# Three bf16 parts of a row factor leave SBUF in one transfer of 1200-byte rows in place of three of 400-byte rows, with the order tables written anew

## The chip, the cores and the metric

One Trainium2 chip, all 8 of its cores. Each core takes 8 of the 64 samples and runs the same program; nothing is exchanged between cores. The time is the device time of the slowest core, in microseconds.

## What is computed

A sample x is 128 channels by T*V = 1600 positions. It is group-normalised, goes through a preactivated attention-like layer, and is added to the result:

```
xn = group_norm(x, 32 groups)
w  = Wa @ xn + ba                                   # 128 x 1600
q  = w*w / max(cumsum(w*w), 1e-12) + denom_bias     # 8 heads of 16 channels
Pi = softmax over positions of (sum of q over a head * temp)
dots = cumsum(w*w*Pi) / (cumsum(Pi) + 1e-8)
y  = Wp @ (-(w*Pi) / (1 + dots)) + bp + xn
out = x + relu(y)
```

## The kernel before, in words

Samples n = 0 to 7 are pipelined by hand. Every engine has its own table in `ORDER`, a list of steps such as `wide.3.0` (step, sample, half or quarter), and executes the steps in exactly that order; a step waits on semaphores for what it reads. So where a step stands in a table decides what stands behind it.

The steps of one sample, with the lines of the profile:

- DVE `stats` (L847, L850), TensorE `mean`, `var` (L442, L481, L482) and ScalarE `devsq`, `rstd` make the normalisation, which goes into the weights (`wa_scaled`).
- TensorE `wide` (L502) is Wa @ x by halves into `w_unit`. ScalarE squares it into g (`sq`, L667) and keeps it in w (`cw`, L673). DVE `cum` (L866) is the running sum, ScalarE `lnc`, `expc` and DVE `ratio` (L874) turn it into q.
- TensorE `heads` (L519) sums q over the heads into `head_ps`, a tile of 128 rows by 100 positions (a row is a sixteenth of the positions of one head). DVE `max` (L879) and TensorE `rowmax` (L527) find the maximum; ScalarE `exph` (L693) makes the row factor e = Pi without its divisor. TensorE `sums`, DVE `d` (L898), ScalarE `lnd` and DVE `lnu` (L909) make the second row factor u.
- GpSimd splits each factor into three bf16 parts that add up to it (`erest`, `elo` at L805, L810; `urest`, `ulo` at L815, L820), in a tile of 128 x 3 x 100 f32 words of which the upper halves are used. Samples 0 and 7 (`DIRECT`) multiply the parts straight with a selection matrix (L553, 12 matmuls a quarter). Samples 1 to 6 go through memory: the parts are written to a `bounce` buffer in HBM (`oute`, `outu`, L390, L409) and read back as a stack of 96 rows (`stacke`, `stacku`, L396, L415), so that 4 matmuls a quarter do (`erow`, `urow`, L542).
- DVE `a` (L917) and `scan` (L927) are the second running sum, ScalarE `lng`, `expg` (L714, L722) its reciprocal, GpSimd `y` (L825) the product with w.
- TensorE `resp` (L609) and `proj` (L618) make the residual and Wp @ y in quarters. For samples 0 to 5 ScalarE takes the relu (`relu`, L741) and GpSimd adds x (`addx`, L830); for samples 6 and 7 one DVE operation does both (`final`, L943). `y.7.3` is done by DVE (L935).
- SP issues every transfer from its own table, in order: the loads, then `oute`, `stacke`, `outu`, `stacku`, and the stores `store.0` to `store.6` (L425, 800 KB each) and `storeh.7.0` to `storeh.7.3` (L429, 200 KB each). `store.n` for n up to 5 waits for `addx.n.1`, `store.6` for `final.6.3`.

The write and the read of one factor, before:

```python
sp.dma_start(bounce[0, n % 2, p].rearrange("r j c -> j r c"), parts_e[n % 2][:, p, :]).then_inc(e_out[n], 16)
sp.wait_ge(e_out[n], 16 * PARTS)
sp.dma_start(stack_e[n % 2][:, :, :], bounce[0, n % 2].rearrange("p r j c -> (p r) j c")).then_inc(e_stacked[n], 16)
```

`fill` (L442 on zeros, 128x504) are matmuls whose result nobody reads; `fill.2.1` issues two of them into `out_unit`.

## Time and profile before

| | us |
|---|---|
| median of 3 runs | 152.08 (151.91 to 152.32) |
| the profiled execution, its own time | 152.34 |
| its span on the slowest core, core 1 | 150.8 |
| spans of the eight cores | 147.6 to 150.8 |
| busy on core 1: TensorE / DVE / ScalarE / GpSimd | 126.7 / 121.3 / 102.7 / 82.2 |

The span runs from the first to the last instruction of a core; the 1.5 us between 150.8 and 152.34 lie around it and belong to no step. An engine's busy time is a sum over the whole span; it does not say in which stretch that engine is the one waited for.

### The profile page before, as it was taken

To read this page: it belongs to the slowest core of one execution; us is meant where nothing else is said; L and a number is where in the kernel's file an instruction comes from. 1 tells how busy PE (TensorE), PEld (TensorE's weight loads), DVE (VectorE), ACT (ScalarE), POOL (GpSimd) and SP (SyncE) were. 2 spreads that over 40 slices of the span, in tenths; PEclk is the share of its full clock that TensorE was granted. 3 is DMA by queue.
4 is the path that set the end of the run, shared out by engine and by line. 5 is a ranking of instruction groups with operands and counts; after the bars stand their busy time and mean duration, and the time that the engine had idled before them with its cause. 6 is when DMAs were issued, how large, how long until landed. Compare 5 with 4: busy or idle time off the path is not lost.

```text
span 150.8 us, 3441 instructions; the slowest of 8 cores (147.6 to 150.8 us)
## 1 busy us (share of the span) xinstructions
PE 126.7 (84%) x973; PEld 82.8 (55%) x973; DVE 121.3 (80%) x157; ACT 102.7 (68%) x167; POOL 82.2 (54%) x106
## 2 busy tenths in 40 slices
PE   5158786986699799976998999998999999999950
PEld 2043643654577596743765647646656665667620
DVE  0337878899969998979999999999978879499540
ACT  3002539858969757999989999999875786715400
POOL 0000392120750135631699699679979699995900
PEclk9999999999959857999999999999999999999999
DMA  3999999100000012003211421431443259150096
GB/s 84 235 311 290 327 357 324 58 7 0 2 0 4 0 41 58 15 17 78 59 29 29 98 53 43 98 74 47 183 128 69 65 208 421 68 215 7 20 406 228
DMA packets 9826, 17.94 MB, mean 119 GB/s; under 512 B 5488, under 2 KB 7536, under 8 KB 9808
## 3 DMA queue, kind: packets, MB, share of 16 engines
...
## 4 chain that ended last, share of the span: by engine, by line
PE 52%; DVE 16%; issue 14%; ACT 9%; DMA 4%; DVEq 1%; ACTq 0%; SPq 0%
PE w_unit L502 13%; PE out_unit L609 10%; PE out_unit L618 10%; DVE g L927 5%; PE scan_unit L553 5%; DMA x<-in_x 4%; PE scan_unit L542 3%; DVE cum L866 3%; PE out_unit L442 2%; PE head_ps L519 2%; DVE bn L847 2%; ACT g L667 2%; DVE cum L874 2%; ACT cum L682 2%; PE head_ps L442 1%
## 5 line engine op out<-in xcount | busy, mean ns | idle before, releaser
L502 PE MATMUL w_unit<-x,wa_scaled 128*128 128x512 f32 (+1 forms) x64 | 31.9, 631 | 5.3 <-ACT w L673 3.7
L825 POOL TENSOR_TENSOR w<-w,r 128x800 f32<-128x800 f32 (+1 forms) x17 | 31.7, 1867 | 6.7 <-ACT r L722 6.7
L609 PE MATMUL out_unit<-x,residual 128*128 128x400 f32 x64 | 27.4, 514 | 0.0
L618 PE MATMUL out_unit<-w,wp_neg 128*128 128x400 f32 x64 | 26.7, 511 | 0.2 <-POOL w L825 0.2
L502 PEld LDWEIGHTS w_unit<-x,wa_scaled 128*128 128x128 f32 x64 | 13.4, 230 | 17.6 <-issue 17.2
L847 DVE BATCH_NORM_STATS2 bn<-x 128x6 f32<-128x400 f32 x32 | 16.1, 563 | 8.4 <-DMA x<-in_x 8.3
L830 POOL TENSOR_TENSOR w<-w,x 128x800 f32<-128x800 f32 x12 | 22.6, 1884 | 0.1
L714 ACT ACTIVATE scan_unit<-g,s_chan 128x800 f32<-128x800 f32 (+1 forms) x18 | 15.5, 860 | 5.8 <-DVE g L927 5.0
L667 ACT ACTIVATE g<-w_unit,bias_w 128x800 f32<-128x800 f32 x16 | 14.8, 925 | 6.2 <-PE w_unit L502 6.0
L722 ACT ACTIVATE r<-scan_unit 128x800 f32<-128x800 f32 (+1 forms) x18 | 13.8, 766 | 7.5 <-PE scan_unit L553 5.4
L927 DVE TENSOR_TENSOR_SCAN g<-g,spare_ps 128x800 f32<-128x800 f32 (+1 forms) x10 | 16.2, 1623 | 1.0 <-DVE g L917 0.9
L673 ACT ACTIVATE w<-w_unit,bias_w 128x800 f32<-128x800 f32 x16 | 14.9, 930 | 1.8 <-PE w_unit L502 1.8
L741 ACT ACTIVATE w<-out_unit,bias_o 128x400 f32<-128x400 f32 x24 | 14.1, 591 | 2.6 <-PE out_unit L618 2.6
L866 DVE TENSOR_TENSOR_SCAN cum<-g,cum,spare_ps 128x800 f32<-128x800 f32 x8 | 15.0, 1878 | 0.8 <-ACT g L667 0.8
L866 DVE TENSOR_TENSOR_SCAN cum<-g,spare_ps 128x800 f32<-128x800 f32 x8 | 14.5, 1812 | 1.1 <-ACT g L667 1.1
L874 DVE SCALAR_TENSOR_TENSOR cum<-cum,g 128x1600 f32<-128x1600 f32 (+2 forms) x10 | 14.7, 1475 | 0.8 <-ACT cum L682 0.8
L618 PEld LDWEIGHTS out_unit<-w,wp_neg 128*128 128x128 f32 x64 | 11.2, 190 | 6.7 <-issue 0.8
L927 DVE TENSOR_TENSOR_SCAN g<-g,s_chan,spare_ps 128x800 f32<-128x800 f32 (+1 forms) x8 | 14.2, 1773 | 0.5 <-DVE g L917 0.5
L678 ACT ACTIVATE cum<-cum,ln_floor 128x1600 f32<-128x1600 f32 (+2 forms) x10 | 13.7, 1372 | 0.2 <-DVE cum L866 0.2
L609 PEld LDWEIGHTS out_unit<-x,residual 128*128 128x128 f32 x64 | 10.7, 190 | 4.7 <-issue 1.4
L682 ACT ACTIVATE cum<-cum 128x1600 f32<-128x1600 f32 (+2 forms) x10 | 12.7, 1271 | 0.1
L917 DVE SCALAR_TENSOR_TENSOR g<-g,scan_unit 128x800 f32<-128x800 f32 x10 | 9.7, 973 | 1.3 <-PE scan_unit L553 1.2
...
## 6 DMA issues: line engine op xcount, KB each, us to landing
...
```

The costliest lines, as they stand in the source:

```text
L502: mm = nc.tensor.matmul(w_unit[:, lo:hi], wa_scaled[n][:, :], xt[n][:, h * HALF + lo:h * HALF + hi], start=True, stop=True)
L609: nc.tensor.matmul(z_at(n, c)[:, lo:hi], residual[n][:, :], xt[n][:, at + lo:at + hi], start=True, stop=False, skip_group_check=True)
L618: mm = nc.tensor.matmul(z_at(n, c)[:, lo:hi], wp_neg[:, :], wt[n][:, at + lo:at + hi], start=False, stop=True, skip_group_check=True)
L667: act.activation(half(gt[n], h), w_unit[:, 0:HALF], ACT.Square, bias=bias_w[:, n:n + 1]).then_inc(wsq_done, 1)
L682: act.activation(cut(cum[n], h), cut(cum[n], h), ACT.Exp, scale=-1.0).then_inc(rcum_done, halves(h))
L714: act.activation(in_unit(scan_unit, n, c), by_quarter(gt[n], n, c), ACT.Ln, scale=s_chan[:, n, 0:1]).then_inc(lng_done, 1)
L825: pool.tensor_tensor(chunk(wt[n], n, c), chunk(wt[n], n, c), chunk(rt[n], n, c), ALU.mult).then_inc(y_pool, 1)
L830: pool.tensor_tensor(chunk(wt[n], n, c), chunk(wt[n], n, c), chunk(xt[n], n, c), ALU.add).then_inc(x_added, 1)
L847: piece = dve.bn_stats(bn[:, n, q, :], xt[n][:, q * QUARTER:(q + 1) * QUARTER])
L866: dve.tensor_tensor_scan(half(cum[n], h), half(gt[n], h), unused(HALF) if n in CUM_BESIDE_PSUM else half(gt[n], h), cum[n][:, HALF - 1:HAL ...
L874: dve.scalar_tensor_tensor(out=cut(cum[n], h), in0=cut(cum[n], h), scalar=RATIO_MAX, in1=cut(gt[n], h), op0=ALU.min, op1=ALU.mult).then_in ...
L927: dve.tensor_tensor_scan(gt[n][:, lo:hi], gt[n][:, lo:hi], unused(hi - lo) if n in SCAN_BESIDE_PSUM else gt[n][:, lo:hi], gt[n][:, lo - 1: ...
```

## The change

In the diff, `e` stands for both factors; `u` is changed alike. The three writes of a factor become one, which waits for the last part; the bounce buffer is laid out by the 128 rows of the tile, and the read picks the 96 stack rows from it as four pieces of 400 bytes each. The host writes the selection weights in the order (row, part) instead of (part, row).

```diff
-            def e_part_out(n, p):
-                if p == 0:
-                    sp.wait_ge(e_done, n + 1)
-                elif p == 1:
-                    sp.wait_ge(e_rest_done, n + 1)
-                else:
-                    sp.wait_ge(e_lo_done, n + 1)
...
-                sp.dma_start(bounce[0, n % 2, p].rearrange("r j c -> j r c"), parts_e[n % 2][:, p, :]).then_inc(e_out[n], 16)
+            def e_parts_out(n):
+                sp.wait_ge(e_lo_done, n + 1)
...
+                sp.dma_start(bounce[0, n % 2], parts_e[n % 2][:, :, :]).then_inc(e_out[n], 16)
             def e_stack(n):
-                sp.wait_ge(e_out[n], 16 * PARTS)
+                sp.wait_ge(e_out[n], 16)
                 wait_spread_before(sp, n, e_spread)
-                sp.dma_start(stack_e[n % 2][:, :, :], bounce[0, n % 2].rearrange("p r j c -> (p r) j c")).then_inc(e_stacked[n], 16)
+                sp.dma_start(stack_e[n % 2][:, :, :], bounce[0, n % 2].rearrange("(j r) p c -> (r p) j c", j=4)).then_inc(e_stacked[n], 16)
-    bounce = nc.dram_tensor("bounce", (2, 2, PARTS, ROWS, 4, SIX), f32, kind="Internal").ap()
+    bounce = nc.dram_tensor("bounce", (2, 2, C, PARTS, SIX), f32, kind="Internal").ap()
-    sel = np.ascontiguousarray(np.tile(pick.transpose(2, 1, 0), (PARTS, 1, 1)))
+    sel = np.ascontiguousarray(np.repeat(pick.transpose(2, 1, 0), PARTS, axis=0))
```

All five order tables are new. Of GpSimd's and SP's the last lines, by steps:

```diff
-        addx.1.1 erest.5 elo.5 y.3.0 urest.5 y.3.1 addx.2.0 ulo.5 erest.6 minus.6 elo.6 addx.2.1 y.4.0 y.4.1
-        urest.6 addx.3.0 ulo.6 y.5.0 addx.3.1 minus.7 erest.7 y.5.1 addx.4.0 elo.7 y.6.0 addx.4.1 y.6.1
-        urest.7 ulo.7 addx.5.0 y.7.0 y.7.1 addx.5.1 y.7.2
+        ulo.4 resid.7 addx.2.0 urest.5 ulo.5 y.3.0 minus.6 y.3.1 erest.6 addx.2.1 elo.6 y.4.0 urest.6 y.4.1
+        ulo.6 addx.3.0 addx.3.1 y.5.0 addx.4.0 y.5.1 addx.4.1 erest.7 elo.7 minus.7 y.6.0 addx.5.0 urest.7
+        ulo.7 y.6.1 addx.5.1 y.7.0 y.7.1 y.7.2
...
+        oute.1 stacke.1 outu.1 stacku.1 oute.2 stacke.2 outu.2 stacku.2 oute.3 outu.3 oute.4 stacke.3
+        stacku.3 stacke.4 outu.5 outu.4 oute.5 stacku.4 stacke.5 stacku.5 store.0 store.1 oute.6 outu.6
+        stacke.6 store.2 stacku.6 store.3 store.4 store.5 store.6 storeh.7.0 storeh.7.1 storeh.7.2
+        storeh.7.3
```

A choice to take statistics on ScalarE is added to the code (`STATS_ON_ACT`), with an empty list, so it issues nothing.

**TensorE, the first normalisation (sample 0), from the first matmul to the first `wide`.** The 128x504 rows are the fills, L442 on mean_var is `mean.0`, L481 and L482 are `var.0`, L502 is `wide.0.0`. Before:

```order
L442 MATMUL spare_ps<-zeros 128x504 x4
L442 MATMUL out_unit<-mean_var,early 128x1 x2
L481 MATMUL out_unit<-mean_var,early 128x1
L482 MATMUL out_unit<-dev_sq,early 128x1
L442 MATMUL out_unit<-zeros 128x504 x2
L502 MATMUL w_unit<-x0,wa_scaled0 128x512
```

After:

```order
L433 MATMUL out_unit<-zeros 128x504 x4
L433 MATMUL out_unit<-mean_var,early 128x1 x2
L433 MATMUL out_unit<-zeros 128x504 x2
L474 MATMUL out_unit<-mean_var,early 128x1
L475 MATMUL out_unit<-dev_sq,early 128x1
L495 MATMUL w_unit<-x0,wa_scaled0 128x512
```

Two fills have moved from behind `var.0` to ahead of it.

**DVE, samples 3, 5, 6 and 7, up to the u factor of sample 5 and the maximum of sample 6.** L917 is `a`, L927 `scan` (of sample 3, in g3), cum3 is the running sum of sample 7 and cum2<-cum2,g1 the `ratio` of sample 6, D is `d.5`, parts_u1 is `lnu.5`, qmax is `max.6`. Before:

```order
L866 SCALAR_TENSOR_TENSOR cum3<-g2,spare_ps 128x800
L927 SCALAR_TENSOR_TENSOR g3<-g3,spare_ps 128x800
L898 SCALAR_TENSOR_TENSOR D<-parts_e1,head_ps 128x100
L874 SCALAR_TENSOR_TENSOR cum2<-cum2,g1 128x1600
L909 SCALAR_TENSOR_TENSOR parts_u1<-D,minus_ebias,head_ps 128x100
L866 SCALAR_TENSOR_TENSOR cum3<-g2,cum3,spare_ps 128x800
L879 TENSOR_REDUCE qmax<-head_ps 128x1
```

After:

```order
L895 SCALAR_TENSOR_TENSOR cum2<-cum2,g1 128x1600
L919 SCALAR_TENSOR_TENSOR D<-parts_e1,head_ps 128x100
L948 SCALAR_TENSOR_TENSOR g3<-g3,spare_ps 128x800
L930 SCALAR_TENSOR_TENSOR parts_u1<-D,minus_ebias,head_ps 128x100
L887 SCALAR_TENSOR_TENSOR cum3<-g2,spare_ps 128x800
L900 TENSOR_REDUCE qmax<-head_ps 128x1
L887 SCALAR_TENSOR_TENSOR cum3<-g2,cum3,spare_ps 128x800
```

The first half of sample 7's running sum now stands behind `lnu.5`, and the second half behind `max.6`.

**GpSimd, from `y.6.0` to the end.** L825 is `y`, L830 is `addx`, L815 and L820 split u of sample 7. Before:

```order
L825 TENSOR_TENSOR w6<-w6,r0 128x800
L830 TENSOR_TENSOR w4<-w4,x4 128x800
L825 TENSOR_TENSOR w6<-w6,r0 128x800
L815 TENSOR_TENSOR parts_u1<-parts_u1 128x100
L820 TENSOR_TENSOR parts_u1<-parts_u1 128x100
L830 TENSOR_TENSOR w5<-w5,x5 128x800
L825 TENSOR_TENSOR w7<-w7,r1 128x400 x2
L830 TENSOR_TENSOR w5<-w5,x5 128x800
L825 TENSOR_TENSOR w7<-w7,r1 128x400
```

After:

```order
L845 TENSOR_TENSOR w6<-w6,r0 128x800
L850 TENSOR_TENSOR w5<-w5,x5 128x800
L835 TENSOR_TENSOR parts_u1<-parts_u1 128x100
L840 TENSOR_TENSOR parts_u1<-parts_u1 128x100
L845 TENSOR_TENSOR w6<-w6,r0 128x800
L850 TENSOR_TENSOR w5<-w5,x5 128x800
L845 TENSOR_TENSOR w7<-w7,r1 128x400 x3
```

`addx.4.1` has moved ahead of `y.6.0`, and `addx.5.1` ahead of `y.7.0` and `y.7.1`.

## Rows read from the trace of the kernel before

**Rows 1.** The page, its head and its line of busy times.

```profile
span 150.8 us, 3441 instructions; the slowest of 8 cores (147.6 to 150.8 us)
PE 126.7 (84%) x973; PEld 82.8 (55%) x973; DVE 121.3 (80%) x157; ACT 102.7 (68%) x167; POOL 82.2 (54%) x106
```

**Rows 2.** Busy time by stretches, core 1: us, five engines, clock, DMA share, GB/s.

```profile
60.00:80.00 20.00, 17.66 (x162) 11.40 (x158) 18.74 (x20) 19.01 (x30) 11.61 (x16) 1.00 0.17 41
80.00:104.00 24.00, 22.77 (x222) 14.51 (x221) 23.68 (x27) 23.29 (x36) 20.18 (x22) 1.00 0.27 64
104.00:144.00 40.00, 39.59 (x313) 25.67 (x314) 32.09 (x38) 25.08 (x45) 34.32 (x29) 1.00 0.39 140
```

**Rows 3.** Span and mean granted TensorE clock of two cores.

```profile
core 0: 148.5 us, clock 0.981
core 1: 150.8 us, clock 0.965
```

**Rows 4.** Timeline of the end: start us, us, engine, line, operation, [idle before].

```profile
121.70 21.44 SPq L425 DMA_DIRECT2D out<-w  x6
...
136.90 1.04 POOL L825 TENSOR_TENSOR w<-w,r 128x400 f32<-128x400 f32 x1 [0.25 <-ACT r L722]
...
140.39 1.88 POOL L830 TENSOR_TENSOR w<-w,x 128x800 f32<-128x800 f32 x1
...
142.22 1.04 POOL L825 TENSOR_TENSOR w<-w,r 128x400 f32<-128x400 f32 x1
...
143.23 4.54 SPq L429 DMA_DIRECT2D out<-w  x4
...
143.74 1.51 PE L618 MATMUL out_unit<-w,wp_neg 128*128 128x400 f32 x4
144.68 1.31 DVE L943 SCALAR_TENSOR_TENSOR w<-out_unit,bias_o,x 128x400 f32<-128x400 f32 x2 [0.84 <-PE out_unit L618]
```

**Rows 5.** Busy time by stretches at the end, columns as in rows 2.

```profile
140.00:142.00 2.00, 2.00 (x11) 1.06 (x10) 0.81 (x2) 1.02 (x2) 2.00 (x2) 1.00 0.00 0
...
146.00:148.00 2.00, 0.00 (x0) 0.00 (x0) 0.00 (x0) 0.00 (x0) 0.00 (x0) 1.00 0.97 381
```

**Rows 6.** The tile `out`: its last group of issues (ns each), and landings.

```profile
L429 SPq DMA_DIRECT2D out<-w x4: 894/1074/1224, 143.2 to 146.8; - x4
...
DMA to landing us min/median/max: 3.7/5.2/6.2
```

**Rows 7.** Timeline of the start, TensorE, columns as in rows 4.

```profile
8.98 0.98 PE L442 MATMUL out_unit<-mean_var,early 128*128 128x1 f32 x4 [4.67 <-DVE mean_var L850]
...
10.38 0.56 PE L481 MATMUL out_unit<-mean_var,early 128*128 128x1 f32 x2 [0.42 <-ACT dev_sq L638]
...
11.23 1.00 PE L442 MATMUL out_unit<-zeros 128*128 128x504 bf16 x2
```

**Rows 8.** Timeline around the u factor of sample 5, columns as in rows 4.

```profile
95.90 1.82 DVE L866 TENSOR_TENSOR_SCAN cum<-g,spare_ps 128x800 f32<-128x800 f32 x1
...
101.45 0.32 DVE L909 SCALAR_TENSOR_TENSOR parts_u<-D,minus_ebias,head_ps 128x100 f32<-128x100 f32 x1
...
102.13 0.89 PE L519 MATMUL head_ps<-cum,headw 128*32 128x100 f32 x32 [0.42 <-DVE parts_u L909]
```

**Rows 9.** The tile `bounce` (issues, ns each, landings of the reads), and timeline rows.

```profile
L390 SPq DMA_DIRECT2D bounce<-parts_e x18: 506/511/653, 52.2 to 111.1; - x18
DMA to landing us min/median/max: 2.2/2.3/4.9
97.42 0.51 SPq L409 DMA_DIRECT2D bounce<-parts_u  x1
100.18 0.31 SPq L415 DMA_DIRECT2D stack_u<-bounce  x1
118.11 0.36 POOL L820 TENSOR_TENSOR parts_u<-parts_u 128x100 f32<-128x100 f32 x1
121.75 0.53 PE L542 MATMUL w_unit<-stack_e,sel 96*128 96x100 bf16 x8
```

More of the change, by code:

```diff
@@ L39 @@
 OUT_QUARTERED = [0, 1, 2, 3, 4, 5, 6, 7]
+STATS_ON_ACT = []
 E_FROM = 5
@@ L51 @@
     "PE": """
-        fill.2.1 fill.2 fill.2 mean.0 var.0 fill.2.1 wide.0.0 bias.0 mean.1 var.1 wide.0.1 bias.1 wide.1.0
-        mean.2 fill.2.1 var.2 wide.1.1 bias.2 heads.0 wide.2.0 mean.3 rowmax.0 wide.2.1 var.3 sums.0 bias.3
-        wide.3.0 erow.0.0 heads.1 wide.3.1 erow.0.1 rowmax.1 mean.4 var.4 wide.4.0 sums.1 urow.0.0 bias.4
-        wide.4.1 urow.0.1 heads.2 wide.5.0 erow.1.0 rowmax.2 resp.0.0 proj.0.0 resp.0.1 erow.1.1 wide.5.1
-        sums.2 proj.0.1 resp.0.2 heads.3 urow.1.0 proj.0.2 rowmax.3 wide.6.0 resp.0.3 urow.1.1 sums.3
@@ L62 @@
-        proj.4.1 rowmax.7 urow.5.0 resp.4.2 resp.4.3 proj.4.2 proj.4.3 urow.5.1 erow.6.0 resp.5.0 proj.5.0
-        sums.7 resp.5.1 erow.6.1 proj.5.1 resp.5.2 urow.6.0 proj.5.2 resp.5.3 proj.5.3 resp.6.0 urow.6.1
-        erow.7.0 resp.6.1 proj.6.0 proj.6.1 erow.7.1 erow.7.2 resp.6.2 proj.6.2 urow.7.0 resp.6.3 proj.6.3
-        erow.7.3 urow.7.1 resp.7.0 urow.7.2 proj.7.0 resp.7.1 proj.7.1 urow.7.3 resp.7.2 resp.7.3 proj.7.2
-        proj.7.3
+        fill.2 fill.2.1 fill.2.1 mean.0 fill.2.1 var.0 wide.0.0 bias.0 mean.1 var.1 wide.0.1 bias.1 mean.2
@@ new lines @@
+        wide.1.0 var.2 fill.2.1 wide.1.1 bias.2 heads.0 wide.2.0 mean.3 rowmax.0 wide.2.1 var.3 sums.0
+        wide.3.0 erow.0.0 bias.3 wide.3.1 heads.1 erow.0.1 mean.4 rowmax.1 wide.4.0 var.4 sums.1 urow.0.0
+        bias.4 wide.4.1 urow.0.1 heads.2 wide.5.0 erow.1.0 rowmax.2 resp.0.0 proj.0.0 resp.0.1 proj.0.1
+        erow.1.1 sums.2 resp.0.2 proj.0.2 wide.5.1 urow.1.0 heads.3 resp.0.3 proj.0.3 rowmax.3 wide.6.0
+        urow.1.1 resp.1.0 sums.3 erow.2.0 proj.1.0 resp.1.1 proj.1.1 erow.2.1 heads.4 wide.6.1 resp.1.3
@@ new lines @@
+        rowmax.4 resp.1.2 proj.1.2 urow.2.0 sums.4 wide.7.0 proj.1.3 urow.2.1 heads.5 erow.3.0 resp.2.1
+        rowmax.5 resp.2.0 erow.3.1 proj.2.0 proj.2.1 wide.7.1 sums.5 resp.2.2 resp.2.3 urow.3.0 proj.2.2
+        proj.2.3 heads.6 urow.3.1 rowmax.6 resp.3.1 erow.4.0 resp.3.0 proj.3.0 erow.4.1 proj.3.1 sums.6
+        resp.3.2 resp.3.3 urow.4.0 proj.3.2 proj.3.3 urow.4.1 erow.5.0 resp.4.0 proj.4.0 erow.5.1 resp.4.1
+        resp.4.2 proj.4.1 urow.5.0 proj.4.2 heads.7 resp.4.3 urow.5.1 erow.6.0 proj.4.3 rowmax.7 resp.5.0
@@ L335, in conv_preact @@
         RES_ON_ACT = [n for n in range(N) if n not in RES_ON_PE]
+        STATS_ON_DVE = [n for n in range(N) if n not in STATS_ON_ACT]
         DMA_SAMPLES = [n for n in range(N) if n not in DIRECT]
@@ L359, in wait_dma_before @@
             if earlier:
-                engine.wait_ge(done[earlier[-1]], 16 * PARTS)
+                engine.wait_ge(done[earlier[-1]], 16)
         def wait_spread_before(engine, n, done):
@@ L429, in store_chunk @@
                 sp.dma_start(chunk(out_v[n], n, c), chunk(wt[n], n, c)).then_inc(stored, 16)
-            steps = {"oute": e_part_out, "stacke": e_stack, "outu": u_part_out, "stacku": u_stack, "store": store,
+            steps = {"oute": e_parts_out, "stacke": e_stack, "outu": u_parts_out, "stacku": u_stack, "store": store,
                      "storeh": store_chunk}
```

128 lines of the change are left out of this document (71 added, 57 removed).

## The prediction

> **What bounds the kernel now.** I read the page's head first, then the cores, then busy time by stretches, then the timeline of the stretches that looked tight. The head [rows 1] names core 1 as the slowest, 150.8 us, with TensorE busy for 126.7 us and DVE for 121.3: two engines near their limit, so the stretches decide. From 60 to 104 us DVE is busy for 18.74 of 20 and 23.68 of 24 us, while TensorE has 2.34 and 1.23 us free [rows 2]: DVE sets the pace. From 104 to 144 us TensorE is busy for 39.59 of 40 us and DVE for only 32.09 [rows 2]: TensorE sets the pace, and its in-order table is worked off without a gap. The change of hands shows at 102.13 us, where `heads.6` starts after 0.42 us of waiting for DVE's `lnu.5` [rows 8].
>
> The last 5 us are a third regime. The last compute is DVE's pair of `final` operations, which ends at 144.68 + 1.31 = 145.99 us [rows 4], and yet the span ends at 150.8. Between 140 and 142 us the DMA engines move nothing, and between 146 and 148 they are busy for 0.97 of the time at 381 GB/s, with every compute engine silent [rows 5]. The reason is SP's queue: `store.5` waits for `addx.5.1`, which GpSimd runs at 140.39 + 1.88 = 142.27 us [rows 4], and `store.6` and the four pieces of sample 7 stand behind it. So 800 + 800 + 4 x 200 KB = 2.4 MB leave from 142.3 us on; at 381 GB/s that is 6.3 us, to about 148.9 us, and the last of them is issued only at 146.8 us and takes at least 3.7 us to land [rows 6], which is 150.5 us. Stores bound the last 4.8 us, and not the arithmetic.
>
> The profiled execution took 152.34 us around its span of 150.8; the median of the runs is 152.08. My sum is of differences, so I take it off the median.
>
> **The transfers themselves.** Removed are 36 issues of 0.51 us each [rows 9], 18.4 us of SP's queue; 12 issues are added, with no row of their shape, bounded by the 0.31 us of a stack read and the 0.65 us of the slowest write [rows 9], so 4 to 8 us. SP waits for the factors anyway, and the freed 10 to 14 us lie beside its waits: nothing. The one write waits for the third part, but so did the read before, which needed all three. A lone write of 50 KB took from 97.42 us to the issue of its read at 100.18, so 2.76 us [rows 9]. The read lands 2.2 to 2.4 us later at best, 4.9 at worst [rows 9]. The smallest cover that I find in the new order is for `erow.6.0`. `stacke.6` now stands behind `outu.6`, which needs `ulo.6`; that ended at 118.47 us [rows 9] and now has `addx.3.0` (1.88 us) behind it instead of ahead, so it ends near 116.6. The read is issued at about 117.1 and lands at 119.4. TensorE came to `erow.6.0` at 121.75 us [rows 9] and comes about 0.9 us earlier now, as `proj.4.3` and `rowmax.7` moved behind it: 120.8. Cover: 1.4 us. Term: 0, bounded by a gain of 0.2 and by the loss of the third rival.
>
> The read is now 384 pieces of 400 bytes in place of 96 of 1600, while the write has 128 of 1200 in place of 384 of 400. The Trainium skill, DMA: Bandwidth & Descriptors, section Specifications, gives 512 B as the least transfer for line rate and says that below it the DMA engines read, modify and write. By it the writes gain and the reads lose, which speaks against this side of the change; the sum would stay the same as long as the cover above lasts, and what it would be without that is the third rival. No row of the kernel before has a 400-byte read, so the trace neither bears it out nor denies it.
>
> **The end of the stores.** `addx.5.1` moves ahead of `y.7.0`. It takes the place in time in which `y.7.0` began, 136.90 us [rows 4], or a little ahead of it where GpSimd has free time, so it ends between 137 and 138.8 us instead of at 142.27. `store.5` leaves at about 138 us, when the DMA engines are idle [rows 5], and `store.6` follows on `final.6.3`, near 139; 1.6 MB at 381 GB/s are gone by 143. So `storeh.7.3` is issued right after `final.7.3`, at 146.1 us instead of 146.8, and finds empty DMA engines. Its landing then is between 2.2 us (the quickest stack read) and 3.7 us (the quickest store before) [rows 6, 9]; I take 2.8, the lone write's 2.76, since it too is a write to HBM and of the like number of rows. Landing at 148.9, the span's end 0.3 us behind as before, 149.2 us: **-1.6 us**, bounds -0.7 and -2.2.
>
> **GpSimd's load ahead of that.** The 1.88 us of `addx.5.1` now stand ahead of `y.7.0`, which started at 136.90 us after only 0.25 us of waiting [rows 4]. GpSimd was busy for 34.32 of 40 us after 104 us [rows 2], so 5.7 us of its time are free, and most of the 1.88 us can fall into them. `y.7.0` then starts between 136.9 and 138.8 us. TensorE needs its result, 1.04 us later, for `proj.7.0`. From that step on the new order has 7 products (two take 1.51 us [rows 4], so 0.75 each) and two spreads (0.53 us each by the nearest row [rows 9]), 6.3 us in all; with TensorE's end at 143.74 + 1.51 = 145.2 us [rows 4] it gets there at about 138.9. A `y.7.0` that starts later than 137.9 us is waited for. In the other direction `y.7.2` no longer waits for `addx.5.1`. Bounds 0 and +1.9; I take **+0.3 us**, near the free end, because of the 5.7 us.
>
> **The start.** The two fills take 1.00 us [rows 7] and now stand between `mean.0`, which ends at 9.96 us, and `var.0`, which started at 10.38: `var.0` can start at 10.97, 0.6 us later, and everything of the normalisation of sample 0 with it. Before, the fills stood where TensorE waited for the weights anyway. DVE has 1.26 us free from 60 to 80 us [rows 2], so something may be taken back by the time TensorE is the bound. Bounds 0 and +1.0 (the fills whole); I take **+0.5 us**.
>
> **The change of hands.** DVE now does `lnu.5` before the first half of sample 7's running sum (1.82 us [rows 8]). `lnu.5` came at 101.45 us and `heads.6` waited for it. It could come up to 1.8 us earlier, and TensorE, which had 1.23 us free from 80 to 104 us [rows 2], would start on its last backlog earlier. Against it: that running sum must still be made before `a.4.0`, which comes later, and GpSimd now holds `y.3.0` back until `lnu.5` is there. Bounds -1.8 and +1.0; I take **-0.6 us**, half of the 1.23.
>
> **Sum:** 0 - 1.6 + 0.3 + 0.5 - 0.6 = -1.4 us, so 152.08 - 1.4 = 150.7 us.
>
> **The rivals.**
>
> First, GpSimd becomes the bound of the end (slower). If it comes to `y.7.0` with no free time used up, `addx.5.1` holds `y.7.0` back by 1.9 us, `proj.7.0` and all behind it follow; the point is 137.9 us, as above, if TensorE's other waits don't shift it. With the start's +0.5 and no gain at the change of hands: -1.6 + 1.9 + 0.5 = +0.8, 152.9 us. For it: 34.32 us of work in 40 [rows 2]. Against it: the 5.7 us left. Chance 0.15.
>
> Second, the middle gives more. Core 0 ends 2.3 us before core 1, with a mean granted clock of 0.981 against 0.965 [rows 3]; the clock is at one of two levels, 2.4 and 1.2 GHz, so a mean lower by 0.016 over 150 us is 4.8 us more at the lower one, or 2.4 us of work at full speed, about the 2.3 us between the two spans. The order of TensorE's work in the stretch where this falls is new. If the slowest core then runs like core 0, or the change of hands gives its 1.8 us, the time is 1.2 to 2.3 us less again: 148.4 to 149.5, say 149.1 us. Chance 0.15. The opposite, more time at the lower clock on the worst core, is a part of the upper end of the range.
>
> Third, the short reads are slow. If each read lands 4.9 us after its issue, the longest that the trace shows [rows 9], instead of 2.3, the cover of 1.4 us at `erow.6.0` is used up and TensorE waits 1.2 us in its full stretch: 151.9 us. Chance 0.06. This is what the 512 B of the Trainium skill's page DMA: Bandwidth & Descriptors (Specifications) would do here.
>
> Fourth, the stores do not part: `store.5` comes early but something else holds `store.6` or the pieces, so that the end stays as it is and the other terms sum to +0.2: 152.3 us, no change. Against it: nothing but `final.6.3` is in front of `store.6`. Chance 0.09.
>
> **How the numbers follow.** The forecast holds 0.55. A measurement of this kernel can tell about 0.3%, 0.46 us, from no change. Faster: 0.51 of the forecast's 0.55 (its terms within their bounds seldom sum to more than -0.5), 0.15 of the second, 0.03 of the third, together 0.69. Within 0.3%: 0.04 of the forecast, 0.03 of the third, 0.07 of the fourth: 0.14. Slower: 0.15 of the first, 0.02 of the fourth: 0.17. The forecast's own range is 149.6 to 151.6 us. To hold 8 in 10 it reaches down to the second rival and up over the fourth: 148.9 to 152.4 us, which leaves out the first.
>
> **What would show it.** Right: `addx.5.1` ends before 139 us, the DMA engines are at work between 138 and 143 us, `storeh.7.3` is issued within 0.2 us of the last `final` and the span ends about 3 us after it instead of 4.8. `var.0` starts near 11.0 us. `erow` never waits for a stack. Wrong: `proj.7.0` waits for GpSimd; a gap on TensorE before `erow.6.0`; a last `final` well off 146 us, which would put the error into the start, the change of hands or the clock; or stores that are still queued when the last `final` ends.

## The result, and the profile after

The changed kernel takes 152.93 us (median of 18 runs, against 152.1 of 18 runs of the kernel before on the same chip): ratio 1.0047, 95% interval 1.0024 to 1.0069. Either kernel has a slower state, which some of its runs fall into; the ratio is that of the other runs. The changed kernel is slower, by 0.7 us, and the prediction of 150.7 us was wrong. The profiled execution took 152.24 us, as good as the 152.34 of the one before, and it is a quick one: its cores need 148.9 us in the mean, against 149.5 in the mean of the runs behind the ratio. So its trace does not show the loss as a sum; it shows two large terms that cancel.

The page's head, which answers to [rows 1]; the slowest core is now core 0:

```profile
span 150.7 us, 3393 instructions; the slowest of 8 cores (146.9 to 150.7 us)
PE 127.0 (84%) x973; PEld 81.6 (54%) x973; DVE 123.5 (82%) x157; ACT 102.9 (68%) x167; POOL 81.9 (54%) x106
```

The instructions are fewer by 48, and DVE, with the same 157 operations, is busy for 2.2 us more. Busy time by stretches, core 0, columns as in [rows 2]:

```profile
60.00:80.00 20.00, 18.34 (x126) 11.32 (x125) 19.43 (x22) 18.52 (x28) 11.07 (x13) 0.95 0.21 56
80.00:104.00 24.00, 23.35 (x216) 14.90 (x216) 22.57 (x24) 21.50 (x33) 19.37 (x22) 0.97 0.14 33
104.00:144.00 40.00, 37.09 (x310) 23.30 (x309) 32.36 (x37) 26.44 (x46) 32.42 (x28) 1.00 0.51 175
140.00:142.00 2.00, 2.00 (x7) 1.14 (x6) 2.00 (x3) 1.08 (x3) 1.65 (x2) 1.00 0.74 307
```

From 140 to 142 us the DMA engines now move 307 GB/s where they moved nothing [rows 5], but from 104 to 144 us TensorE has 2.91 us free where it had 0.41 [rows 2].

**What was gained.** The end, core 0, in the timeline:

```profile
137.75 1.89 POOL L850 TENSOR_TENSOR w<-w,x 128x800 f32<-128x800 f32 x1
139.59 1.03 POOL L845 TENSOR_TENSOR w<-w,r 128x400 f32<-128x400 f32 x1
139.71 2.79 SPq L416 DMA_DIRECT2D out<-w  x2
...
143.43 5.44 SPq L420 DMA_DIRECT2D out<-w  x4
...
147.83 0.63 DVE L964 SCALAR_TENSOR_TENSOR w<-out_unit,bias_o,x 128x400 f32<-128x400 f32 x1 [0.71 <-PE out_unit L611]
```

The first row is `addx.5.1`, ahead of `y.7.0`. `store.5` leaves right behind it, at 139.71 us. The tile `out`, its last issues and all landings:

```profile
L420 SPq DMA_DIRECT2D out<-w x4: 332/332/333, 143.4 to 148.5; - x4
...
DMA to landing us min/median/max: 1.9/3.4/7.4
```

The four issues take 0.33 us each, not 0.89 to 1.22, and the quickest landing is 1.9 us, not 3.7 [rows 6]. The last `final` ends at 147.83 + 0.63 = 148.46 us, the span 2.25 us later. On all cores this is 2.25 to 2.32 us, before it was 4.8 to 5.0: 2.6 us gained.

**What was lost.** The last `final` itself comes later: 148.46 us instead of 145.99 on the slowest cores, a mean over the eight of 146.6 instead of 144.2. To see where, I took two marks on DVE that both kernels pass with the same work between them: the second running sums of samples 0 and 4 (`scan.0.0`, `scan.4.0`). Means over the eight cores, and in brackets the least and the most:

| stretch, us | before | after |
|---|---|---|
| start to `scan.0.0` | 47.9 | 47.8 |
| `scan.0.0` to `scan.4.0` | 55.7 (54.8 to 56.9) | 57.8 (56.4 to 58.4) |
| `scan.4.0` to the end of the last `final` | 40.6 (40.4 to 40.8) | 41.0 (40.7 six times, 42.1 on cores 0 and 2) |
| from there to the span's end | 4.9 | 2.3 |

So DVE needs 2.1 us more for the same operations, and cores 0 and 2 need 1.4 more behind that. Group by group the operations of DVE in that stretch have the same mean length in both kernels to within 5%, with one exception (219 ns before, 473 after on core 0): `ebias`, the exponential's bias, which handles one element per partition. The timeline of core 1 around sample 3's:

```profile
71.89 1.88 POOL L845 TENSOR_TENSOR w<-w,r 128x800 f32<-128x800 f32 x1 [0.75 <-ACT r L726]
...
72.45 1.34 DVE L910 SCALAR_TENSOR_TENSOR ebias<-top,c_row 128x1 f32<-128x1 f32 x1
...
73.95 0.19 POOL L778 TENSOR_SCALAR minus_ebias<-ebias 128x1 f32<-128x1 f32 x1 [0.18 <-DVE ebias L910]
```

The GpSimd operation is `y.1.0`; it ends at 73.77 us, and `ebias.3` on DVE, begun in its middle, ends at 73.79. In the kernel before, core 0, the same step found GpSimd idle (waiting for it):

```profile
73.23 0.22 DVE L889 SCALAR_TENSOR_TENSOR ebias<-top,c_row 128x1 f32<-128x1 f32 x1
73.37 1.82 DVE L874 SCALAR_TENSOR_TENSOR cum<-cum,g 128x1600 f32<-128x1600 f32 x1
73.62 1.62 POOL L774 TENSOR_SCALAR minus_ebias<-ebias 128x1 f32<-128x1 f32 x1 [1.51 <-DVE ebias L889]
```

There it is GpSimd's one-element `minus` that takes 1.62 us instead of 0.19, up to the end of DVE's `ratio` (75.19 us), which costs nobody anything. Cores 0 and 2 of the changed kernel have a second such meeting of the two engines, at `ebias.7` (core 0):

```profile
126.80 1.88 POOL L850 TENSOR_TENSOR w<-w,x 128x800 f32<-128x800 f32 x1
126.81 1.88 DVE L910 SCALAR_TENSOR_TENSOR ebias<-top,c_row 128x1 f32<-128x1 f32 x1
```

On the other six cores `ebias.7` takes 0.21 to 0.24 us. In the kernel before it met GpSimd too, for 1.1 to 1.8 us on all cores, but there DVE had idle time behind it, and the tail was the same 40.6 us from `scan.4.0`. The Trainium skill, SBUF — State Buffer, section Who interferes with whom, says that a DVE instruction with two inputs in SBUF contends with a GpSimd instruction that reads SBUF, because its second input comes through a read interface that the two share, and that the order of issue decides which of them blocks. `ebias` reads `top` and `c_row`, both in SBUF, and the traces agree: begun second, the one-element operation ends 0.02 us after its neighbour. DVE's running sums and maxima, whose second operand lies in PSUM or is missing, keep their length beside GpSimd (`scan` has means of 1875 and 1870 ns before, 1875 and 1869 after).

**The clock in that stretch.** The means over the cores hide a second thing, TensorE's clock. Cores whose granted clock stayed at 1.00 (2.4 GHz) from 46 us to `scan.4.0` need 54.8 to 55.0 us for DVE's stretch before (cores 0, 2, 3 and 4) and 56.4 after (core 3 alone): 1.6 us more. Before, the other four cores have 3.4 or 6.9 us at 0.50 (1.2 GHz) between 49.8 and 58.4 us, and need 55.8 to 56.9. After, six cores have 3.4 us at 0.50 between 52.9 and 58.0 us, and six (all but 3 and 4) have another 3.4 us at 0.50, which begins between 75.9 and 78.1 us; no core had that before. Core 1 has only the second one and needs 57.5 us, 1.1 more than core 3. Busy time by stretches, core 1 of the changed kernel, and then core 1 of `e12_minus_first` (below), which is the changed kernel without the meeting at `ebias.3`:

```profile
72.00:76.00 4.00, 2.95 (x19) 1.59 (x18) 3.88 (x5) 2.94 (x7) 2.67 (x4) 0.99 0.18 40
76.00:80.00 4.00, 3.72 (x14) 2.42 (x15) 4.00 (x5) 3.66 (x7) 3.63 (x4) 0.58 0.13 43
...
72.00:76.00 4.00, 3.47 (x23) 2.22 (x23) 3.86 (x5) 4.00 (x9) 2.61 (x3) 1.00 0.19 40
76.00:80.00 4.00, 3.95 (x55) 2.52 (x55) 4.00 (x5) 3.49 (x7) 3.83 (x4) 1.00 0.12 43
```

Around and behind the long `ebias.3`, from 72 to 76 us, TensorE is busy for 2.95 of 4 us, and then its clock falls; without the meeting it is busy for 3.47. Core 3 was as idle (2.83 of 4 us) and kept 1.00, so the idle time does not lower the clock every time.

### The profile page after: what moved, and what is told of

It reads as the page before. It is cut to its first block, busy times and chain, and to the rows that moved or that the text cites. A ratio compares the mean times of both kernels' runs of the same rounds, so it can differ in the third digit from the quotient of the medians.

```text
span 150.7 us, 3393 instructions; the slowest of 8 cores (146.9 to 150.7 us)
## 1 busy us (share of the span) xinstructions
PE 127.0 (84%) x973; PEld 81.6 (54%) x973; DVE 123.5 (82%) x157; ACT 102.9 (68%) x167; POOL 81.9 (54%) x106
## 4 chain that ended last, share of the span: by engine, by line
PE 41%; DVE 27%; issue 16%; ACT 9%; DMA 4%; DVEq 1%; ACTq 0%; SPq 0%
PE w_unit L495 11%; DVE g L948 8%; PE out_unit L602 7%; PE out_unit L611 7%; DVE cum L887 6%; DMA x<-in_x 4%; DVE g L938 4%; PE scan_unit L535 3%; DVE cum L895 3%; PE out_unit L433 3%; PE scan_unit L546 3%; PE head_ps L512 2%; DVE bn L868 2%; ACT scan_unit L718 2%; DVE ebias L910 2%
## 5 line engine op out<-in xcount | busy, mean ns | idle before, releaser
L845 POOL TENSOR_TENSOR w<-w,r 128x800 f32<-128x800 f32 (+1 forms) x17 | 32.9, 1934 | 10.3 <-ACT r L726 10.0
L611 PE MATMUL out_unit<-w,wp_neg 128*128 128x400 f32 x64 | 28.0, 529 | 0.0
L602 PE MATMUL out_unit<-x,residual 128*128 128x400 f32 x64 | 27.9, 526 | 0.0
```

The lines of the kernel that those rows point to most:

```text
L602: nc.tensor.matmul(z_at(n, c)[:, lo:hi], residual[n][:, :], xt[n][:, at + lo:at + hi], start=True, stop=False, skip_group_check=True)
L611: mm = nc.tensor.matmul(z_at(n, c)[:, lo:hi], wp_neg[:, :], wt[n][:, at + lo:at + hi], start=False, stop=True, skip_group_check=True)
L845: pool.tensor_tensor(chunk(wt[n], n, c), chunk(wt[n], n, c), chunk(rt[n], n, c), ALU.mult).then_inc(y_pool, 1)
```

## The experiments

All ratios are to the kernel before, run in the same session on the same chip, with 95% intervals. That kernel's own median lay between 152.1 and 152.8 us from session to session, so a difference of 0.4% or less between ratios of two sessions shows nothing. The sessions are: the result; `e1` to `e4`; `e5` to `e8`; `e9` to `e11`; `e12` to `e14`.

**The first theory: a late read in the tail.** From the start of `heads.6` to the last `final` the kernel before takes 43.7 to 44.1 us, the changed one 45.5 on six cores and 46.9 on cores 0 and 2; this is called the tail below. I took these 1.8 us for the loss. TensorE's waits of core 1 after 104 us:

```profile
109.24 0.52 PE L535 MATMUL scan_unit<-stack_u,sel 96*128 96x100 bf16 x8 [0.76 <-DMA stack_u<-bounce]
112.02 0.53 PE L535 MATMUL scan_unit<-stack_u,sel 96*128 96x100 bf16 x8 [0.85 <-ACT scan_unit L718]
117.40 0.53 PE L535 MATMUL scan_unit<-stack_u,sel 96*128 96x100 bf16 x8 [0.39 <-ACT scan_unit L718]
```

The first waits for sample 4's read, which stood behind two writes in SP's table. Core 7 has the same wait; on the other six the wait in its place is for ScalarE, 0.75 to 0.76 us.

`e1_u4_first`:

```diff
-  outu.5 outu.4 oute.5 stacku.4 stacke.5 stacku.5
+  outu.4 stacku.4 outu.5 oute.5 stacke.5 stacku.5
```

> The changed kernel with SP's table in sample order: outu.4 and stacku.4 ahead of outu.5. In its profile TensorE waits 0.76 us at urow.4.0 (109.24 us on core 1) for the stack of u.4, because outu.4 stands behind outu.5, which needs ulo.5 at 101.6 us, while ulo.4 was there at 98.6. Theory (the queue order costs time where TensorE is the bound): this wait goes, stack_u of sample 4 lands by about 104 us, the time falls by 0.5 to 0.8 us against the changed kernel, ratio to the kernel before 0.999 to 1.002. Rival (the products have moved ahead of the spreads and the wait only passes on to ScalarE's ln and exp of sample 4): the wait for the DMA goes but a wait for lng of like size stays at urow.4.1, ratio stays 1.003 to 1.007.

Measured: 152.9 us, ratio 1.001 (0.9982 to 1.0038). The wait for the transfer is gone, and a wait of 0.75 us for ScalarE stands in the same place; the tail is 45.5 us on six cores, as before (46.8 and 48.5 on cores 0 and 2). The ratio lies where the theory had it, but the wait went where the rival had it, and the median is that of the changed kernel, 152.9: no gain is shown. On these cores the read was not the last thing waited for.

`e2_addx_early`: the kernel before with one step of GpSimd's moved.

```diff
-  y.7.0 y.7.1 addx.5.1 y.7.2
+  addx.5.1 y.7.0 y.7.1 y.7.2
```

> The kernel before with one edit in GpSimd's table: addx.5.1 ahead of y.7.0 and y.7.1. Theory (the last stores are bound by the DMA engines because store.5 waits for addx.5.1): the span ends 2 to 2.5 us after the last final instead of 4.8; y.7.0 starts up to 1.9 us later, proj.7.0 stands 1.7 us behind its end in the kernel before, so the last final moves by 0 to 0.5 us: ratio 0.984 to 0.992. Rival (GpSimd becomes the bound of the end): the last final moves by 1.5 us or more and the ratio is 0.995 to 1.002.

Measured: 150.02 us, ratio 0.981 (0.9773 to 0.9846). The span ends 2.3 to 2.5 us after the last `final`, and the tail is 43.7 to 44.4 us, in the mean 0.1 more than before. The end of the stores is worth 1.9% by itself, and GpSimd's load ahead of `y.7.0` costs next to nothing.

`e3_one_transfer`: the orders of the kernel before, with the one write in the place of the third.

```diff
-  oute.1.0 oute.1.1 oute.1.2 stacke.1 outu.1.0 outu.1.1 outu.1.2 stacku.1
+  oute.1 stacke.1 outu.1 stacku.1
```

> The kernel before in all its order tables, with the one transfer of 1200-byte rows in the place of each third one (and the read in pieces of 400 bytes, and the weights to match). Theory (the transfers are covered and change nothing by themselves): ratio 0.998 to 1.002, write 1.9 to 2.2 us to landing, read 2.4 to 2.7. Rival (the 400-byte reads or the later landing cost time at a spread): TensorE waits for a stack, ratio above 1.003.

Measured: 152.16 us, ratio 0.995 (0.9923 to 0.9978). The transfers alone gain a little, more than the theory's range allowed. In the profile DVE's stretch from `scan.0.0` has a mean of 55.1 us (54.8 to 55.8) instead of 55.7; but its best cores are no better than before (54.8), and what differs in the mean is that one core has a stretch at the lower clock there and not four (core 6 waits 0.78 us for a read instead). So this profile does not show how the transfer itself gains.

`e4_three_transfers`: the opposite, the new orders with three writes in the place of the one.

> The changed kernel's order tables with the three transfers of the kernel before, each in the place of the one. Theory (the loss lies in the order tables and not in the transfers): ratio 1.003 to 1.010, as the changed kernel or a little above it, since three issues of 0.51 us stand in a row ahead of stacku.4. Rival (the one transfer with its 400-byte reads makes the loss): ratio below 1.000.

Measured: 155.24 us, ratio 1.018 (1.012 to 1.0239), above the theory's range. The new orders rest on the short transfer: without it TensorE waits 1.4 to 2.2 us for `stacku.4` and 0.5 to 1.4 us for `stacke.6` on all eight cores, and `scan.4.0` to the last `final` takes 42.7 to 44.0 us.

`e5_cum_later`, on top of `e1_u4_first`, with ScalarE's steps behind `cum.7.1` moved along:

```diff
-  cum.7.0 max.6 cum.7.1 maxh.6 a.4.0 ebias.6 scan.4.0 a.4.1
+  cum.7.0 max.6 maxh.6 a.4.0 ebias.6 scan.4.0 cum.7.1 a.4.1
```

> The changed kernel with SP's table in sample order (as e1) and, besides, DVE's second half of sample 7's running sum (cum.7.1) moved from ahead of a.4.0 to behind scan.4.0, ScalarE's lnc.7.1 and expc.7.1 behind lng.4.0. In the changed kernel both halves stand ahead of a.4.0, so scan.4.0 starts 4.8 us after heads.6 where it was 3.3 before, TensorE waits 0.76 + 0.85 + 0.39 us for the stack and for lng of samples 4 and 5, and from heads.6 to the last final it takes 45.5 us instead of 43.8 on every core. Theory (the change of hands gave nothing since the running sum was only pushed in front of sample 4's scan): scan.4.0 starts about 1.9 us earlier, the waits for lng of sample 4 go, heads.6 to the last final takes 44.0 to 44.7 us, ratio 0.988 to 0.996. Rival (TensorE's new order, products ahead of spreads, makes the waits whatever DVE does): 45.3 us or more stay, ratio 0.999 to 1.005.

Measured: 157.25 us, ratio 1.0347 (1.0307 to 1.0386), tails of 49.2 to 52.2 us. Both theory and rival missed, because the edit made a wait of its own. ScalarE, core 1:

```profile
108.81 0.93 ACT L718 ACTIVATE scan_unit<-g,s_chan 128x800 f32<-128x800 f32 x1 [2.35 <-DVE g L938]
```

`lng.4.0` waits for both halves of `a.4`, and the second now stood behind `cum.7.1`.

`e6_both`: `e3_one_transfer` and `e2_addx_early` together.

> The kernel before in its order tables, with the one transfer (e3) and addx.5.1 ahead of y.7.0 (e2). Theory (the two gains are apart, one in the middle and one in the stores at the end): the ratios multiply, 0.995 x 0.981 = 0.976, so 0.972 to 0.981. Rival (both gains come out of the same late stores or the same clock): ratio 0.981 or above.

Measured: 149.55 us, ratio 0.9824 (0.9803 to 0.9846). It has the lowest median here. Its ratio is that of the rival, no lower than the 0.981 of the stores' edit alone; but that one is from another session, and the two intervals overlap, so how much of the transfer's 0.5% is left beside it stays open.

`e7_fills_back`: the changed kernel with the fills behind `var.0` again.

```diff
-  mean.0 fill.2.1 var.0 wide.0.0
+  mean.0 var.0 fill.2.1 wide.0.0
```

> The changed kernel with one edit in TensorE's table: fill.2.1 behind var.0, as before. The prediction had the two fills delay everything by 0.5 us. The trace of the changed kernel has 3.78 us from mean.0 to wide.0.0 (3.68 before). Theory (the fills fit almost wholly into the wait for devsq.0): the distance is 3.6 to 3.7 us and the time is that of the changed kernel within 0.1 us, ratio 1.002 to 1.007. Rival (the prediction's term): the time falls by 0.5 us or more, ratio 1.002 or below, and heads.0 starts 0.5 us earlier on most cores.

Measured: 153.29 us, ratio 1.0037 (1.001 to 1.0064). `mean.0` to `wide.0.0` takes 3.67 us with the fills back and 3.78 with them ahead; before it was 3.67. The start is worth 0.1 us.

This profile shows something that the changed kernel's own does not. TensorE waits on six cores for the read of sample 4 (0.90 to 1.93 us) and on three of them for that of sample 6 as well, at `erow.6.0` (0.89 to 0.95 us). TensorE, core 4 and core 0:

```profile
110.52 0.53 PE L535 MATMUL scan_unit<-stack_u,sel 96*128 96x100 bf16 x8 [1.93 <-DMA stack_u<-bounce]
...
123.19 0.53 PE L535 MATMUL w_unit<-stack_e,sel 96*128 96x100 bf16 x8 [0.92 <-DMA stack_e<-bounce]
```

These six cores have tails of 46.9 to 48.6 us, the other two 45.5, and `ebias.7` is long (0.84 to 1.94 us) on the same six. The edit is at the start of the kernel and does not touch these transfers, so late reads are something that the new SP table has in some executions and not in others.

`e8_pool_sp_new`: GpSimd's and SP's new tables with the other three of the kernel before.

> The new code with the new tables of GpSimd and SP alone, TensorE, ScalarE and DVE in the order of the kernel before. Theory (the gains, the transfer and the early store.5, lie with GpSimd and SP, the loss with the tables of the three others): ratio 0.975 to 0.988, heads.6 to the last final 43.7 to 44.5 us, span's end 2.3 us behind the last final. Rival (SP's or GpSimd's new order makes the loss by itself): heads.6 to the last final 45 us or more, or heads.6 later than 103 us, ratio 0.995 or above.

Measured: 160.82 us, ratio 1.0546 (1.0505 to 1.0586), for a reason that says nothing on the loss. TensorE, core 0:

```profile
94.08 0.82 PE L534 MATMUL scan_unit<-stack_e,sel 96*128 96x100 bf16 x8 [4.68 <-DMA stack_e<-bounce]
```

`stacke.3` stands behind `oute.4` in the new SP table, and `elo.4`, which `oute.4` needs, stands behind an `addx` for which GpSimd waits 5.64 us: the old ScalarE table has its relu later. So these two tables can't be taken over without the others.

`e9_cum_last`: as `e5_cum_later`, with both halves of `a.4` ahead of `cum.7.1`.

```diff
-  cum.7.0 max.6 cum.7.1 maxh.6 a.4.0 ebias.6 scan.4.0 a.4.1 scan.4.1 ratio.7.0 ratio.7.1 d.6 lnu.6
+  cum.7.0 max.6 maxh.6 a.4.0 ebias.6 scan.4.0 a.4.1 scan.4.1 ratio.7.0 cum.7.1 d.6 lnu.6 ratio.7.1
```

> The changed kernel with stacku.4 right behind outu.4 (as in e1_u4_first), and the second half of sample 7's running sum (cum.7.1) moved behind scan.4.1 on DVE, so that BOTH halves a.4.0 and a.4.1 stand ahead of it (in e5_cum_later a.4.1 stood behind it, and lng.4.0 waits for both). ScalarE's lnc.7.1 and expc.7.1 follow to places behind lng.4.1. Theory (the 1.8 us of the tail are waits for lng.4.0, which waits for a.4.1, which stands behind cum.7.0 and cum.7.1): a.4.1 ends 5.6 to 6.1 us after the start of heads.6 instead of 7.5; TensorE's waits of 0.75, 0.85 and 0.40 us for lng at urow.4.0, urow.4.1 and urow.5.0 shrink to under 0.3 us each; from heads.6 to the last final 43.9 to 44.6 us instead of 45.5; ratio to the kernel before 0.984 to 0.995. Rival (TensorE's own order, or GpSimd, sets the tail, and the waits only move): the tail stays at 45.2 us or more, ratio 1.00 to 1.01. Second rival: heads.7 or ratio.7.1 comes late now, with a wait for DVE of over 0.5 us at heads.7.

Measured: 158.74 us, ratio 1.0426 (1.0378 to 1.0473). The theory fell: the waits of 0.77 and 0.85 us for `lng` stay. DVE, core 6:

```profile
105.80 0.99 DVE L938 SCALAR_TENSOR_TENSOR g<-g,scan_unit 128x800 f32<-128x800 f32 x1 [0.81 <-PE scan_unit L535]
...
117.75 2.36 DVE L895 SCALAR_TENSOR_TENSOR cum<-cum,g 128x801 f32<-128x801 f32 x1 [1.43 <-ACT cum L686]
```

With `cum.7.1` out of its way `a.4.0` waits 0.81 us for TensorE's `erow.4.0` and starts when it did. What makes the tail longer than in the changed kernel was not taken apart; `ratio.7.1` now comes late.

`e10_lnu_first`: `e6_both` with one part of the change to DVE (ScalarE's `lnc.7.0` moved along).

```diff
-  ebias.5 cum.7.0 scan.3.1 d.5 ratio.6 lnu.5 cum.7.1
+  ebias.5 scan.3.1 d.5 ratio.6 lnu.5 cum.7.0 cum.7.1
```

> The orders of the kernel before, one transfer for the parts, addx.5.1 early (as e6_both, ratio 0.982), and one part of the change to DVE: lnu.5 ahead of cum.7.0, so that cum.7.0 and cum.7.1 stand together between lnu.5 and a.4.0 (ScalarE's lnc.7.0 moves behind cw.7.1 with it, as in the change). Theory (this is what costs the tail): heads.6 starts 0.2 to 1.2 us after less wait, earlier than in e6_both, but a.4.1 ends 7.3 to 7.9 us behind heads.6 instead of 6.0, TensorE then waits for lng at urow.4, and the stretch from heads.6 to the last final grows from 43.7 to between 44.4 and 45.6 us; ratio 0.980 to 0.990, so nothing gained over e6_both. Rival (my prediction's term for the change of hands was right, and something else costs the tail): heads.6 comes 0.5 to 1.8 us earlier, the tail stays at 43.7 to 43.9 us, ratio 0.970 to 0.979.

Measured: 152.92 us, ratio 1.0037 (1.0005 to 1.0069), so 3.4 us slower than `e6_both`, and worse than the theory said: tails of 47.0 us on seven cores, against 43.7. TensorE, core 1:

```profile
98.33 0.89 PE L510 MATMUL head_ps<-cum,headw 128*32 128x100 f32 x32 [0.42 <-DVE parts_u L928]
...
102.07 0.46 PE L518 MATMUL head_ps<-mats,qmax 128*128 128x128 f32 x2 [2.06 <-DVE qmax L898]
...
103.17 2.52 PE L609 MATMUL out_unit<-w,wp_neg 128*128 128x400 f32 x4
```

`heads.6` starts at 99.3 us in the mean, with `e6_both`'s order at 100.0: the change of hands does give 0.7 us. But `max.6` now stands behind 3.7 us of running sums, and `rowmax.6` waits 2.06 us for it. Then the four products take 2.52 us instead of 1.51 [rows 4]. Nothing of the 0.7 us reaches the end. Core 6 has the same wait, and not the slow products:

```profile
102.51 0.46 PE L518 MATMUL head_ps<-mats,qmax 128*128 128x128 f32 x2 [2.06 <-DVE qmax L898]
...
103.49 1.51 PE L609 MATMUL out_unit<-w,wp_neg 128*128 128x400 f32 x4
```

Its granted clock stayed at 1.00, and its tail is 45.4 us, inside the theory's range; the other seven have 3.4 us at 0.50 there. So of the 3.3 us that the tail grows by, 1.6 go with the clock. This order is also not quite that of the change, which has `max.6` between the two halves of the running sum and so behind one of them only.

`e11_addx_late`: the changed kernel with `addx.5.1` back between `y.7.1` and `y.7.2`.

> The changed kernel with only addx.5.1 put back between y.7.1 and y.7.2. Theory (the gain at the end of the stores is in the changed kernel whole, and the rest of the change costs more than it): from the last final to the span's end 4.7 to 5.2 us instead of 2.3; the tail from heads.6 to the last final stays at 45.4 to 46.0; ratio to the kernel before 1.018 to 1.028. Rival (addx.5.1 ahead of y.7.0 is what makes the tail 1.8 us longer, GpSimd as the bound): the tail falls to 43.7 to 44.3 us, ratio 1.000 to 1.010.

Measured: 154.84 us, ratio 1.0186 (1.0128 to 1.0244), tails 45.5 us on all cores, and 3.7 to 4.1 us from the last `final` to the end. So the gain of the stores is in the changed kernel (1.4%, of two sessions; 3.7 to 4.1 is less than the 4.7 to 5.2 that I expected), and the longer tail is not GpSimd's doing. Without it the change costs 1.9%.

**The second theory: DVE stands still beside GpSimd.** This is what the marks on DVE and the lengths of `ebias` led to.

`e12_minus_first`: the changed kernel with two neighbours of GpSimd exchanged.

```diff
-  addx.0.0 y.1.0 minus.3 erest.3
+  addx.0.0 minus.3 y.1.0 erest.3
```

> The changed kernel with two neighbours on GpSimd exchanged: minus.3 (a product of one element per partition, which waits for ebias.3) ahead of y.1.0 (128x800, 1.88 us), so that GpSimd is idle when DVE comes to ebias.3. DVE's order and all else are as in the changed kernel. Theory (a DVE operation with two operands in SBUF stands still while a GpSimd operation that began before it runs): ebias.3 takes 0.22 us instead of 1.33 to 1.54 on all cores, scan.4.0 and all behind it come 1.0 to 1.3 us earlier, ratio to the kernel before 0.994 to 0.999 (changed kernel: 1.0047). Rival (the long ebias.3 is a way of writing down a wait of DVE that it has anyway, and goes over to the next operation): the 1.1 us turn up as idle time or as another long operation before scan.4.0, and the ratio stays at 1.002 to 1.007.

Measured: 152.36 us, ratio 1.0016 (0.9987 to 1.0046). Core 0 in the timeline:

```profile
71.99 0.22 DVE L910 SCALAR_TENSOR_TENSOR ebias<-top,c_row 128x1 f32<-128x1 f32 x1
72.38 0.19 POOL L778 TENSOR_SCALAR minus_ebias<-ebias 128x1 f32<-128x1 f32 x1 [1.70 <-DVE ebias L910]
72.53 1.88 POOL L845 TENSOR_TENSOR w<-w,r 128x800 f32<-128x800 f32 x1
...
79.42 3.72 POOL L850 TENSOR_TENSOR w<-w,x 128x800 f32<-128x800 f32 x2
82.44 0.72 DVE L910 SCALAR_TENSOR_TENSOR ebias<-top,c_row 128x1 f32<-128x1 f32 x1
```

`ebias.3` is down to 0.22 us on every core. From `scan.0.0` to `scan.4.0` it now takes 56.2 to 56.7 us, a mean of 56.5 instead of 57.8: 1.3 us back, although `ebias.4` meets an `addx` for 0.5 us. The shorter `ebias.3` less that would leave 0.8 us; the other 0.5 goes with the clock, as no core has a stretch at 0.50 that begins near 76 us any more. The ratio missed the theory's range and its interval overlaps the changed kernel's, so the time by itself shows no gain. Cores 4 and 5 have tails of 47.0 and 46.9 us. They have the meeting at `ebias.7` (0.8 and 1.2 us), but ahead of it TensorE waits for the read of sample 6, 1.02 us on core 4 and 0.68 on core 5, and counted from `scan.4.0` their `a.6.0` comes 1.4 and 0.8 us later than core 6's. Core 4:

```profile
121.85 0.53 PE L535 MATMUL w_unit<-stack_e,sel 96*128 96x100 bf16 x8 [1.02 <-DMA stack_e<-bounce]
```

`e13_minus_both`: also `e1_u4_first`'s edit, and

```diff
-  y.5.1 addx.4.1 erest.7 elo.7 minus.7
+  y.5.1 minus.7 addx.4.1 erest.7 elo.7
```

> As e12_minus_first, with the read of sample 4 ahead of sample 5's write (e1_u4_first) and with minus.7 moved from behind elo.7 to ahead of addx.4.1 on GpSimd, so that ebias.7 meets no GpSimd operation on any core. Theory: the tail from heads.6 to the last final is then the same on all cores, 45.3 to 45.7 us, with ebias.7 at 0.22 us everywhere, and ratio 0.987 to 0.995. Rival (cores 0 and 2 have their longer tail from TensorE's clock): they keep 46.8 us or more with a short ebias.7, ratio 0.995 to 1.0.

Measured: 150.65 us, ratio 0.9903 (0.9864 to 0.9942). `ebias.7` takes 0.21 to 0.24 us and the tail 45.5 us on all eight cores, with granted clocks between 0.954 and 1.0. The theory holds as a whole: three steps moved in two tables, `minus.3`, `minus.7` and `stacku.4`, take the changed kernel from 1.0047 to 0.9903. Against `e12_minus_first`, in the same session, it gains 1.1%; the run does not say how much of this is the meeting at `ebias.7` and how much the earlier read of sample 4, which also keeps TensorE from waiting for it.

`e14_y_first`: `e6_both` with the opposite exchange.

```diff
-  minus.3 y.1.0 erest.3
+  y.1.0 minus.3 erest.3
```

> e6_both (orders of the kernel before, one transfer, addx.5.1 early; ratio 0.982) with the opposite exchange: y.1.0 ahead of minus.3 on GpSimd. Theory: ebias.3 on DVE meets y.1.0 and takes 1.1 to 1.6 us instead of 0.22, from scan.0.0 to scan.4.0 DVE needs 55.9 to 56.4 us at best instead of 54.8, ratio 0.987 to 0.993. Rival: the place of a GpSimd operation beside DVE does not matter as long as nobody waits for its result, ratio 0.980 to 0.984.

Measured: 150.4 us, ratio 0.9883 (0.9867 to 0.9899), with no overlap with `e6_both`'s interval. Core 0 in the timeline:

```profile
72.06 1.88 POOL L843 TENSOR_TENSOR w<-w,r 128x800 f32<-128x800 f32 x1 [0.37 <-ACT r L724]
72.81 1.14 DVE L908 SCALAR_TENSOR_TENSOR ebias<-top,c_row 128x1 f32<-128x1 f32 x1
```

`ebias.3` takes 1.14 to 1.16 us on all cores, and the best cores need 55.7 to 55.9 us for DVE's stretch instead of 54.8. Two neighbours exchanged on GpSimd cost 0.85 us. The two versions are of different sessions, but the kernel before differs by less than 0.1 us between these. This is the cleanest test of the meeting, since here no core gets the stretch at the lower clock near 76 us.

## Why the prediction was wrong

- **The change of hands** (-0.6 us, bounds -1.8 and +1.0) is the step that failed. I took the instant at which DVE gives the lead to TensorE for the start of `heads.6`, and reckoned that an earlier `lnu.5` would bring it forward. `heads.6` starts at 100.8 us in the mean, before at 100.3. What decides is `scan.4.0`, which comes 2.0 us later; from there on both kernels take 40.6 to 40.7 us. Ahead of it DVE has the same work in both orders, so moving `lnu.5` ahead of `cum.7.0` could gain nothing there. Moved alone, with both halves of the running sum ahead of `max.6`, it costs 3.4 us (`e10_lnu_first`).
- What the term left out was that the **length** of DVE's operations depends on what GpSimd does beside them. I compared the order of each engine with itself and priced operations by their means; `ebias` at 0.2 us I did not price at all. Its meeting with `y.1.0` is 1.1 to 1.3 us on every core, that at `ebias.5` 0.2, and on two cores that at `ebias.7` goes with 1.35 us more at the end. For `ebias.3` this was shown both ways: `e12` takes it out of the trace, and `e14` puts it into another order and loses 0.85 us. For `ebias.7` it is shown less well: in the changed kernel's trace it is the only difference of that size between cores 0 and 2 and the others, but in `e7` and `e12` late reads come with it, and `e13` moves the read too. The rest of the 2.1 us is 0.2 us on the core without any lower clock, which no run took apart, and about 0.4 more in the mean, the net effect of the stretches at the lower clock. The one that begins between 75.9 and 80.2 us is found only with the new orders and the long `ebias.3`: on 42 of 56 cores of the seven profiles that have both, on none of the 16 of `e12` and `e13`.
- **The end of the stores** (-1.6 us, bounds -0.7 and -2.2) was right as a mechanism and too small: -2.6 us. The landing was 1.9 us where I took 2.8, since I had priced a write that meets empty DMA engines by a write to the bounce buffer, and the issue fell from up to 1.22 us to 0.33. (In the prediction's account of the kernel before, 142.3 + 6.3 is 148.6 and not 148.9 us; nothing rests on it.)
- **GpSimd's load ahead of `y.7.0`** (+0.3): nothing, the 5.7 us of free time held all of it. The first rival has the right sign and the wrong mechanism: neither `proj.7.0` nor anything near it waits for GpSimd.
- **The start** (+0.5): +0.1. The fills run beside the step from `mean.0` over ScalarE to `var.0`.
- **The transfers** (0, gain of 0.2 at most): in the old orders a gain of 0.5%, 0.8 us, whose cause the profile does not show; in the new ones the one transfer is worth 1.3% (`e4_three_transfers` against the changed kernel). The ratios compared there are of two sessions. The reads land later, with medians of 2.5 and 3.0 us for the two factors on core 1 where it was 2.3 and 2.4. In the changed kernel's profile the third rival did not come: `erow.6.0` waits for no stack, and the one wait for a read, 0.76 us on cores 1 and 7, cost nothing. But it did come on three cores of `e7` and two of `e12`, with 0.7 to 1.0 us at `erow.6.0`, so the cover of 1.4 us is not always there. How often the changed kernel's other runs had it is not known; as its profile is of a quick run, a part of the 0.7 us may lie here.
- **TensorE from 104 us on** was expected to work without a gap. It has waits of 0.76, 0.85 and 0.4 us, but `scan.4.0` to the last `final` takes as long as before: up to this size they are slack and not the loss. A wait for the read beyond the 0.75 us for ScalarE is not: in `e7` it is up to 1.93 us, and the tails grow.

With the measured terms the sum is -2.6 + 0.1 + 2.0 + up to 1.4 on the worst core, between -0.5 and +0.9 us by core; the median moved by +0.7. Of the signs that the prediction named, `addx.5.1` ended before 139 us on seven cores and at 139.6 on core 0, the stores parted as described, and one sign of being wrong came: a last `final` well off 146 us, at 148.46 on the slowest core.
